# Channel totals of five layer norms: four f32 matmuls replaced by eight bf16 matmuls on a high and a low part

## The diff under test

Five of the eight norms' totals (`LN_X1` and `LN_X2_0`, wide; `LN_A1`, `LN_X2_1` and `LN_F0`, split) no longer multiply the f32 sums by `ones_f`. VectorE first writes each sum as a bf16 high part (a cast) and a bf16 low part (the sum less the high part), for values and squares, four instructions of 1024 columns in all. TensorE multiplies both parts by the bf16 `ones_bf` and adds them in PSUM. The parts lie in the space of `sqb` and of the old `r_b` and `mr_b`. The other three totals (`LN_A0`, `LN_F1A`, `LN_F1B`) stay f32.

```diff
--- before.py
+++ after.py
@@ -43,6 +43,9 @@
 
 FIN_V = (9, 11, 13, 15)
 FIN_S = (0, 1, 2, 3, 4, 5, 6, 7, 8, 10, 12, 14)
+
+
+TWO_PART = (LN_X1, LN_X2_0, LN_A1, LN_X2_1, LN_F0)
 
 
 ITEM_B = (0, 48)
@@ -115,6 +118,7 @@
         s_sq = sem("s_sq")
         v_as = sem("v_as")
         v_aq = sem("v_aq")
+        v_two = sem("v_two")
         t_tot = sem("t_tot")
         s_m = sem("s_m")
         v_m = sem("v_m")
@@ -225,6 +229,10 @@
         acc_s = at("acc_s", T, TH, F32)
         acc_q = at("acc_q", T + 4096, TH, F32)
         sqb = at("sqb", T + 8192, TH, F32)
+
+        s_two = at("s_two", T + 8192, 2 * TH, BF16)
+        q_hi = at("q_hi", LNB, TH, BF16)
+        q_lo = at("q_lo", LNB + 2048, TH, BF16)
         xf = at("xf", RC, 4 * TH, F32)
         rA = at("rA", RC + 16384, TH, BF16)
         mrA = at("mrA", RC + 18432, TH, BF16)
@@ -618,20 +626,31 @@
                                  sub512(acc_q, sub), start=True, stop=True)
                 q.then_inc(t_tot, 1)
 
+            def totals_two(ev, sub, pm, pq):
+
+                t.wait_ge(v_two, 4 * (TWO_PART.index(ev) + 1))
+                c = sub * TS
+                t.matmul(pm, ones_bf[:, :], s_two[:, 2 * c:2 * c + TS], start=True, stop=False)
+                t.matmul(pm, ones_bf[:, :], s_two[:, 2 * c + TS:2 * c + 2 * TS],
+                         start=False, stop=True)
+                t.matmul(pq, ones_bf[:, :], q_hi[:, c:c + TS], start=True, stop=False)
+                return t.matmul(pq, ones_bf[:, :], q_lo[:, c:c + TS], start=False, stop=True)
+
             def totals_wide(ev):
                 t.wait_ge(v_as, NEV * (ev + 1))
                 t.wait_ge(v_aq, NEV * (ev + 1))
-                totals(PART[ev], P[2], P[3], (0, 1), 0)
+                if ev in TWO_PART:
+                    totals_two(ev, 0, P[2][:, 0:TS], P[3][:, 0:TS])
+                    totals_two(ev, 1, P[2][:, TS:TH], P[3][:, TS:TH]).then_inc(t_tot, 1)
+                else:
+                    totals(PART[ev], P[2], P[3], (0, 1), 0)
 
             def totals_split(ev, sub):
                 t.wait_ge(v_as, NEV * (ev + 1))
                 t.wait_ge(v_aq, NEV * (ev + 1))
                 if sub == 1:
                     t.wait_ge(v_m, 2 * (PART[ev] + 1))
-                t.matmul(P[3][:, 0:TS], ones_f[:, :], sub512(acc_s, sub),
-                         start=True, stop=True)
-                t.matmul(P[3][:, TS:TH], ones_f[:, :], sub512(acc_q, sub),
-                         start=True, stop=True).then_inc(t_tot, 1)
+                totals_two(ev, sub, P[3][:, 0:TS], P[3][:, TS:TH]).then_inc(t_tot, 1)
 
             def stage_c(h):
                 n = ITEM_C[h]
@@ -1061,6 +1080,21 @@
                     v.wait_ge(v_aq, n - 1)
                 v.tensor_add(acc_q[:, :], acc_q[:, :], sqb[:, :]).then_inc(v_aq, 1)
 
+            def two_parts(ev):
+
+                n = 4 * TWO_PART.index(ev)
+                hi = bass.AP(s_two, 0, [[2 * TH, 128], [TH, 2], [1, TS]])
+                lo = bass.AP(s_two, TS, [[2 * TH, 128], [TH, 2], [1, TS]])
+                acc = bass.AP(acc_s, 0, [[TH, 128], [TS, 2], [1, TS]])
+                v.wait_ge(v_as, NEV * (ev + 1))
+                v.wait_ge(v_aq, NEV * (ev + 1))
+                v.tensor_copy(hi, acc).then_inc(v_two, 1)
+                v.tensor_copy(q_hi[:, :], acc_q[:, :]).then_inc(v_two, 1)
+                v.wait_ge(v_two, n + 1)
+                v.tensor_sub(lo, acc, hi).then_inc(v_two, 1)
+                v.wait_ge(v_two, n + 2)
+                v.tensor_sub(q_lo[:, :], acc_q[:, :], q_hi[:, :]).then_inc(v_two, 1)
+
             def setup():
                 v.memset(ones_bf[:, :], 1.0 / D).then_inc(v_set, 1)
                 v.memset(ones_f[:, :], 1.0 / D).then_inc(v_set, 1)
@@ -1182,6 +1216,7 @@
                     v.wait_ge(xf_in[q % 4], 16 * (q // 4 + 1))
                     if q >= 1:
                         sums(LN_X1, tok(xf, 0), tok(xf, q % 4), q)
+                two_parts(LN_X1)
                 mean_rstd_wide(LN_X1, rA, mrA)
                 for d in range(NDC):
                     j = NDC + d
@@ -1223,6 +1258,7 @@
                     residual(0, d)
                     if d >= 1:
                         sums(LN_X2_0, tok(attn_0, 0), tok(attn_0, d), d)
+                two_parts(LN_X2_0)
                 mean_rstd_wide(LN_X2_0, r_b, mr_b)
                 for d in range(NDC):
                     norm2(0, d)
@@ -1252,6 +1288,8 @@
                         for q in (2 * (i - 2), 2 * (i - 2) + 1):
                             if q >= 1:
                                 sums(LN_A1, tok(attn_1, 0), tok(attn_1, q), q)
+                        if i == 9:
+                            two_parts(LN_A1)
                     if i in (11, 13):
                         mean_rstd_split(LN_A1, (i - 11) // 2)
                     if 14 <= i <= 29:
@@ -1259,6 +1297,8 @@
                         residual(1, d)
                         if d >= 1:
                             sums(LN_X2_1, tok(attn_1, 0), tok(attn_1, d), d)
+                        if i == 29:
+                            two_parts(LN_X2_1)
                     if i in (31, 33):
                         mean_rstd_split(LN_X2_1, (i - 31) // 2)
                     if i == 34:
@@ -1284,6 +1324,7 @@
                 for d in range(1, NDC):
                     v.wait_ge(s_ff, d + 1)
                     sums(LN_F0, tok(ff_0, 0), tok(ff_0, d), d)
+                two_parts(LN_F0)
 
             def final_1(d):
                 final(NDC + d, of_pass(ff_1, 0, d), of_pass(r_b, 0), of_pass(mr_b, 0),
```

## What the kernel has to compute

```python
def _layernorm(x, axis=-1, eps=1e-5):
    m = jnp.mean(x, axis=axis, keepdims=True)
    v = jnp.var(x, axis=axis, keepdims=True)
    return (x - m) / jnp.sqrt(v + eps)

# x: (8, 2048, 2048), one (2048, 2048) of it per core
x = x + _layernorm(attn(_layernorm(x)))   # proj 2048->4096, gate, conv, scan, proj 4096->2048
x = x + _layernorm(ffn(_layernorm(x)))    # gate/up 2048->6144, silu, down 6144->2048
```

## The kernel as it stood

| | |
|---|---|
| time, median of 3 | 3444.53 us (3444.53 to 3444.94) |
| profiled execution: time, span | 3443.56 us, 3442.0 us (slowest core) |
| spans of the 8 cores | 3436.8 to 3442.0 us |
| PE busy | 98% |
| DVE busy | 38% |
| ACT busy | 25% |
| chain that ended last | PE 95%, DMA 1%, DVE 1%, issue 1% |
| granted TensorE clock, mean | 0.997 of full speed |

### Its profile

One profiled execution on the slowest core, in us unless ns is written; L12 is line 12 of the kernel. 1 busy time (PEld: TensorE's weight loads), 2 busy tenths in 40 slices (PEclk: granted clock), 3 DMA queues, 4 the chain that ended last, 5 costly groups with the idle time before them and its releaser, 6 DMA issues.

```text
span 3442.0 us, 39834 instructions; the slowest of 8 cores (3436.8 to 3442.0 us)
## 1 busy us (share of the span) xinstructions
PE 3384.8 (98%) x16117; PEld 1613.3 (47%) x16428; DVE 1324.2 (38%) x1358; ACT 875.3 (25%) x867; POOL 199.7 (6%) x311
## 2 busy tenths in 40 slices
PE   6999999999999999999999999999999999999998
PEld 2444444444444444444444444444444444446667
DVE  5777775537777774042442210111122210001115
ACT  4655552235555521122111100111100000001112
POOL 0111100001111000000000000000000000000000
PEclk9999999999999999999999999999999999999999
DMA  7444448744444495444665446555366744431126
GB/s 157 73 75 75 74 76 177 167 73 74 74 74 74 83 199 92 44 40 37 95 101 58 37 39 90 75 77 69 32 86 94 126 37 40 40 47 52 50 65 199
DMA packets 69765, 279.66 MB, mean 81 GB/s; under 512 B 8016, under 2 KB 10192, under 8 KB 57296
## 3 DMA queue, kind: packets, MB, share of 16 engines
q0 software_dynamic: 34704, 188.78, 42.2%
q1 hardware_dynamic: 34880, 88.32, 8.1%
HBM read 528.74 MB, written 37.75 MB: 165 GB/s over the span
## 4 chain that ended last, share of the span: by engine, by line
PE 95%; DMA 1%; DVE 1%; issue 1%; SPq 1%; another core or an unknown queue 0%; ACT 0%; DVEq 0%; ACTq 0%
PE P L491 84%; PE P L765 8%; DMA out<-ost 1%; PE P L558 1%; DMA xh<-x 1%; SPq L386 1%; DVE tmph L1079 0%; DVE cbuf L1111 0%; PE P L513 0%; DVE ln L1082 0%; SPq L381 0%; PE P L633 0%; PE P L631 0%; DVE ost L1242 0%
## 5 line engine op out<-in xcount | busy, mean ns | idle before, releaser
L491 PE MATMUL P<-ln,wB 128*128 128x512 bf16 x3888 | 862.3, 379 | 4.6 <-DVE mr_b L1040 0.4
L491 PE MATMUL P<-ln,wD 128*128 128x512 bf16 x3011 | 660.5, 379 | 3.2
L491 PE MATMUL P<-attn,wD 128*128 128x512 bf16 x3010 | 660.3, 379 | 3.3
L491 PEld LDWEIGHTS P<-ln,wB 128*128 128x128 bf16 x3968 | 388.2, 98 | 469.2 <-issue 1.5
L1233 DVE SCALAR_TENSOR_TENSOR fuse<-P,usc_s,gtmp 128x1024 bf16<-128x1024 f32 x96 | 123.2, 1284 | 1061.5 <-PE P L491 1053.8
L491 PEld LDWEIGHTS P<-ln,wD 128*128 128x128 fp8e4 x3072 | 300.6, 98 | 363.8 <-issue 2.3
L491 PEld LDWEIGHTS P<-attn,wD 128*128 128x128 fp8e4 x3072 | 300.6, 98 | 363.1 <-issue 1.1
L491 PE MATMUL P<-comb,wC 128*128 128x512 bf16 x2006 | 441.1, 379 | 3.0 <-ACT attn L924 0.8
L1111 DVE SCALAR_TENSOR_TENSOR cbuf<-P,chanv_s,cbuf 128x1023 f32<-128x1023 f32 (+2 forms) x192 | 246.0, 1281 | 235.9 <-ACT cbuf L876 221.8
L956 ACT ACTIVATE gtmp<-P,gsc_s 128x1024 bf16<-128x1024 f32 x96 | 107.0, 1114 | 895.7 <-PE P L491 881.2
L765 PE MATMUL P<-fuse,wE 128*128 128x256 bf16 (+1 forms) x2274 | 332.2, 307 | 1.6
(11 more groups left out here) (125 smaller groups left out, 1661.2 us busy)
## 6 DMA issues: line engine op xcount, KB each, us to landing
wB<-wig POOLq DMA_DIRECT2D x64, 1024.0 KB, 9.9
wD<-wgu POOLq DMA_DIRECT2D x96, 512.0 KB, 9.9
wE<-wd POOLq DMA_DIRECT2D x48, 768.0 KB, 6.1
wC<-wo POOLq DMA_DIRECT2D x32, 1024.0 KB, 11.0
xf<-x SPq DMA_DIRECT2D x32, 512.0 KB, 11.5
wd<-wE SPq DMA_DIRECT2D x16, 768.0 KB, 3.2
xh<-x SPq DMA_DIRECT2D x16, 512.0 KB, 16.1
xq<-x SPq DMA_DIRECT2D x16, 512.0 KB, 12.9
```

Of the source, the lines that this page charges most:

```text
L491: mm = t.matmul(ps[:, sub * TS:(sub + 1) * TS], w[:, w0 + k * 128:w0 + (k + 1) * 128], mov[:, k * TH + sub * TS:k * TH + (sub + 1) * TS], ...
```

## Measured

About level: a run takes 0.27% less time than it did.

The kernel with the change took 3434.82 us in the median, and the kernel before, run beside it, 3444.46 us. The ratio is 0.9973, with a 95% interval of 0.9963 to 0.9982: 9.6 us less by the medians, 6 to 13 us by the interval. Each time here is the median over all executions, while the ratios and intervals leave out those in which the cores of a die showed a lower granted clock and took some per cent longer, so a ratio can differ a little from the quotient of the medians.

A forecast was written before the change was run, and what follows sets the result against it. TensorE was taken to bound the kernel where the change acts (95% of the chain that ended last). 3444.5 us less 8.5 for five norms gave 3436.0, plus perhaps 0.1: predicted 3436.1 us, range 3434.8 to 3438.2.

The forecast's parts named there:

- The sum: Whole kernel: 3444.5 - 8.5 = 3436.0 us, plus perhaps 0.1 us for the first wide norm's possible wait.
- the sum's main term: TensorE's queue, five norms' totals: four f32 matmuls (3.43 us) become eight bf16 (1.73 us), 1.70 us each, 8.5 us saved.
- The close place: First wide norm: parts ready at 604.6 to 605.0, TensorE's totals begin at 605.33; no wait or at most 0.5 us.
- The other side: VectorE's steps end every norm's wait, 4.2 us each: 21 us against 8.5 saved, 3457 us; slower by over 0.2%: 0.04.

## Afterwards

### Why the prediction was right

Forecast were 3436.1 us with a range of 3434.8 to 3438.2; measured were 3434.82 us beside 3444.46 before. This is at the fast edge of the range, inside it by 0.02 us. The sum gave 8.4 us for the gain, and the medians differ by 9.6: that the time still fell inside is luck, but the mechanism does not hang on it, as the 8.5 us of the sum's main term were found where they were expected.

**The main cause** is the time of f32 passes taken out of TensorE's queue, and it is shown. The four f32 matmuls of a norm took 3.43 us, and the eight bf16 matmuls in their place took 1.73 us, in a queue that has work nearly all the time (busy for 2723.2 of 2724.0 us between 606 and 3330 us on core 0) and is 96% of the chain. Take the stretch from the first changed totals to those of `LN_F1A`, the next totals behind the last changed ones. In it the kernel before needs 2735.4 us on a core and the kernel after 2726.9 us, on all eight cores within 0.1. That is 8.5 us, or 1.7 for each of five norms. With the high parts multiplied alone, another twenty bf16 matmuls less, the stretch fell to 2722.5 us and the time to 3428.91 us, beside 3442.65 for the kernel before on that chip.

**The saving is the same for both kinds of norm.** The forecast had the split norms give as much as the wide ones. With only the two wide norms changed, the stretch was 2731.9 to 2732.0 us: 3.4 us from two norms, 5.1 from the other three.

**VectorE's four steps are hidden.** They were forecast at 3.9 to 4.2 us and took 3.67: two casts of 0.69 us and two subtractions of 1.22 us, which overlap a little. With the parts made and waited for, but f32 matmuls kept in the totals, the kernel took 3442.59 us beside 3442.65, and the stretch was 2735.3 to 2735.4 us, that of the kernel before. So neither the steps nor the wait cost anything.

The Trainium skill, VectorE: DVE Perf Modes, section "The perf-mode tier table", lets an f32 copy in SBUF run at twice the rate of an f32 operation on two tensors. The rows agree in kind, 0.69 us for a cast to bf16 and 1.22 us for a subtraction, with one bf16 operand, of the same 1024 columns.

**The close place was less close than forecast, and two others were as close.** The slack is the time from VectorE's last step to the totals. In the first wide norm it was put at 0.3 to 0.7 us, with at most 0.5 us of waiting. In the kernel after, it was 3.1 to 8.2 us over the eight cores. Three things were off. The steps were sized a little long. The time at which the parts would be ready was added up 0.1 to 0.2 us too late: 600.61 us and 3.9 to 4.2 give 604.5 to 604.8. And the end of the last sum was read on one core, where it was the nearest of the eight to the totals (4.7 us). On core 1 of the same execution the sums ended 10.2 us ahead of the totals (592.78 and 603.03). The arrival of the tiles of x moves this point: on core 1 VectorE waited 3.84 us for the last tile, until 590.36, while on core 2 it waited until 590.53 for an earlier one and had three more to add.

One step of the forecast was wrong: that in the split norms the sums end at least one item of 13.8 us ahead of the totals. In the kernel before, the last sum of `LN_A1` on core 2 is

```profile
1561.28 1.23 DVE L1062 TENSOR_TENSOR acc_q<-acc_q,sqb 128x1024 f32<-128x1024 f32 x1 [0.18 <-ACT sqb L829]
```

and ends at 1562.51, only 7.4 us before the totals at 1569.89; in `LN_X2_1` it was 6.7 us. In the kernel after, 3.7 and 3.1 us of slack were left there, on all cores, so these norms were as close as the first wide one on its closest cores. Only `LN_F0` (20 us left) had an item's length. The steps were hidden all the same, since 3.67 us fit into either, and the sum did not change.

**The other side**, 4.2 us of waiting in every norm, did not come. What it would take was shown by making the parts three times over: then TensorE waited 3.6 us in `LN_A1` and 4.3 in `LN_X2_1`, on four of the eight cores another 3.7 to 4.3 us in the first wide norm (1.3 on a fifth), and not at all in the two norms with 18 and 20 us of slack, and the kernel took 3450.74 us beside 3442.65.

**What stays open** is the part of the measured 9.6 us beyond the 8.5 in the stretch. The interval of the ratio, 6 to 13 us, holds 8.5, and so does the median of the eight cores' spans in the two profiles, 3439.05 us before and 3430.6 after. The parts of the kernel outside the stretch differ from core to core: the time from the `LN_F1A` totals to the end was 98.1 to 101.3 us before and 98.5 to 103.8 after. Much of that is one wait, before the very last totals, for VectorE's sums. It was 2.1 or 2.2 us on most cores, but 4.3 and 4.2 on cores 2 and 4 before and 6.1 on core 7 after; core 2 and core 7 are the slowest of their executions. On core 7 VectorE had itself waited for output transfers (2.63 and 0.90 us). The change leaves these totals as they were, and the kernel before has such waits too, so nothing ties this scatter to the change. That it makes up the remaining microsecond is not shown.

### What to carry to other kernels

In a queue that is always full, price a small matmul by the distance from its start to the start of what follows it, in passes, and not by its recorded duration (eight f32 records of 592 ns took 3.43 us, eight bf16 records of 379 ns 1.73). An f32 matmul with a stationary operand that bf16 holds exactly can be two bf16 matmuls at half the time. The extra work may go to another engine as long as it ends before the totals are due; read that slack for every norm and on all cores, since in two norms it was far below what was forecast, and in the first wide one it differed by 5 us between cores. Once the slack is spent, a wait can cost more than its length: behind waits of 3.6 to 4.3 us the matmuls ran at half the clock for a while, some 6 us more for three waits on one core.

### What the runs showed of the hardware that was not expected

With the parts made three times, TensorE on core 0 stood idle 3.6 to 4.3 us at a time, and after each such wait the granted clock was 0.50 to 0.58 for a few microseconds, against 1.00 before. Matmuls of 512 columns then started 0.42 to 0.43 us apart instead of 0.216. On core 2, behind a wait of 1.34 us, they kept 0.216 and the clock 1.00. On core 0 the three waits came to 12.0 us and the slow matmuls behind them to some 6 us more. The Trainium skill, TensorE: Matmul & The Clock Gate, section "What's actually happening", describes a gate on the array's clock that is set by how busy TensorE has been; the rows agree with its two levels, 1.2 and 2.4 GHz. The kernel before and the kernel after have no idle time of this length inside the stretch, and there the clock stayed up (1.00). Behind it they do: after the 4.3 us wait for the last totals on core 2 before, the granted clock from 3425 to 3430 us was 0.50, and after the 6.1 us wait on core 7 after it was 0.50 from 3415 to 3425.
